# One call that turns a token block and gives its expert affinities, in a mixture-of-experts stage on one core

## The chip, the core and the metric

One Trainium2 chip, one core of it. The metric is the device time of one execution in microseconds, lower is better; the median of three runs is given. Engines: TensorE (PE, with PEld for its weight loads), VectorE (DVE), ScalarE (ACT), GpSimd (POOL) and SyncE (SP), which issues DMAs.

## The reference, cut to what matters

A two-layer decoder in float32 on 4 x 1024 tokens of 256 features. Each layer has attention, cross-attention and a feed-forward part, each followed by a layer norm. The change touches the feed-forward part of the first layer, a mixture of 8 experts in which each token goes to the one expert with the largest affinity:

```
x = input_features.reshape(-1, 256)
aff = x @ centroids.T                       # 4096 x 8
assign = argmax(aff, axis=1)
alpha = sigmoid(aff at assign)
h  = layernorm(x, ln_g[e], ln_b[e])         # e = the token's expert
h  = relu(h @ w1[e].T + b1[e])              # 256 -> 1024
ye = x + h @ w2[e].T + b2[e]                # 1024 -> 256
out = alpha * ye + (1 - alpha) * x
x = layernorm(x + out)
```

## The kernel before, in words

The token stream X lies in SBUF as 128 partitions x 2 halves of the features x 4096 tokens. The program is a row of stages: delta attention, gated cross-attention, the expert stage, a recurrence, cross-attention and a feed-forward stage. Each stage is made of phases; a phase writes one instruction list for each engine, synchronised by semaphores, and ends in a barrier of all engines. There is no planner: each engine's order is the order written.

The expert stage (`expert_stage`, L1342) has four phases.

Phase A (L1376 to L1438) turns the stream to token-major form and computes the affinities, in 8 tiles of 512 tokens, as a loop of four passes with two tiles each. For a tile, ScalarE copies X into one staging buffer XS (L1403); PE transposes its 8 blocks of 128 x 128 into PSUM (L1417) and then multiplies the same 8 blocks with the centroids (8 columns) into a PSUM tensor for all tokens (L1420); ScalarE copies the turned tile to XTM (L1405); VectorE makes bn_stats of its four groups of 128 tokens (L1433). ScalarE's next staging copy waits until PE has finished with XS (`turned`). Behind the loop VectorE makes 32 bn_aggr (L1438). PE starts when four small tensors have landed (L1409). Meanwhile SP issues four small DMAs, and then the experts' weights as 8 DMAs of W1 (L1391) and 8 of W2 (L1393), 1 MB each, that are waited for only in phase C.

Phase B (L1441 to L1569) sorts the tokens by expert. VectorE runs a serial chain in which nearly each operation waits for the one before (`then`, L1516): the affinities' copy (L1523), the one-hot of the largest (to L1529), a wait for two matmuls on PE that count them (L1509, L1510; `counted`), a scan over the 32 token groups, the number of 128-row blocks of each expert, the list of each block's expert (L1550 to L1553), and each token's position in the sorted order (L1555 to L1562). ScalarE takes a square root (L1501) and the sigmoid (L1503). Then, for each of the 32 token groups, VectorE normalises it into one of four buffers (L1568) and POOL scatters it to DRAM by an indirect DMA (L1493).

Phase C runs a loop over 40 blocks of 128 sorted rows with the experts' weights picked by the block list. It ends with VectorE's bias and the store of each block. Phase D gathers the rows back, and adds, norms and turns them.

Of the kernel before, what the change touches and what calls it, by code (L numbers as in the profile page):

```python
# [7 lines left out]
P = 128  # L8
D = 256
C2 = D // P  # L10
# [3 lines left out]
NT = 512  # L14
TILES = TOK // NT
# [5 lines left out]
ALU = mybir.AluOpType  # L21
ACT = mybir.ActivationFunctionType
AX = mybir.AxisListType
ds = bass.ds
# [1317 lines left out]
def expert_stage(nc, X, ones_mean, ident, w, sorted_in, sorted_out, zeros_written):  # L1342
    EX, FF = 8, 1024
    KF = FF // P
    CH = TOK // P
    TC = NT // P
    BLOCKS = (TOK + EX * (P - 1)) // P
    BLOCKS += BLOCKS % 2
    with Phase(nc, "moe") as ph:
        W1 = ph.sb("W1", [P, EX, C2, FF])  # L1350
        W2 = ph.sb("W2", [P, EX, KF, D])
        XTM = ph.sb("x_tokens", [P, CH, D])
        stage_buf = ph.sb("stage_buf", [P, 2 * NT])
        XS = stage_buf[:].rearrange("p (c t) -> p c t", c=C2)
        NTM = stage_buf[:].rearrange("p (r d) -> p r d", r=4)
        cent = ph.sb("cent", [P, C2, EX])
        stats = ph.sb("stats", [P, CH, 6])
        MV = ph.sb("mean_var", [P, CH, 2])
        std = ph.sb("std", [P, CH])
# [8 lines left out]
        ps_aff = ph.ps("ps_aff", [P, CH, EX])  # L1368
# [7 lines left out]
        with Phase(nc, "moeA") as pa:  # L1376
            ps_x = [pa.ps(f"ps_x{b}", [P, TC, D]) for b in range(2)]
            staged = pa.sem("staged")
            turned = pa.sem("turned")
            copied = pa.sem("copied")  # L1380
            stats_done = pa.sem("stats_done")
            block = pa.block()

            @block.sync
            def _(sp):
                sp.dma_start(cent[:], w["L0_ffn_centroids"].rearrange("(c p) e -> p c e", p=P)).then_inc(small_loaded, 16)
                sp.dma_start(ln_g[:], w["L0_ffn_ln_g"]).then_inc(small_loaded, 16)
                sp.dma_start(ln_b[:], w["L0_ffn_ln_b"]).then_inc(small_loaded, 16)
                sp.dma_start(b1[:], w["L0_ffn_b1"]).then_inc(small_loaded, 16)
                for e in range(EX):  # L1390
                    sp.dma_start(W1[:, e, :, :], w["L0_ffn_w1"][e].rearrange("(c p) f -> p c f", p=P)).then_inc(w1_loaded, 16)  # L1391
                for e in range(EX):
                    sp.dma_start(W2[:, e, :, :], w["L0_ffn_w2"][e].rearrange("(c p) f -> p c f", p=P)).then_inc(w2_loaded, 16)  # L1393

            @block.scalar
            def _(act):
                act.sem_inc(turned, 1)
                act.sem_inc(copied, 2)
                with act.Fori(0, TILES // 2) as i:
                    for h in range(2):  # L1400
                        n = i * 2 + h
                        act.wait_ge(turned, n + 1)
                        nc.scalar.activation(XS, X[:, :, ds(n * NT, NT)], ACT.Copy).then_inc(staged, 1)  # L1403
                        act.wait_ge(turned, n + 2)
                        nc.scalar.activation(XTM[:, ds(n * TC, TC), :], ps_x[h][:], ACT.Copy).then_inc(copied, 1)  # L1405

            @block.tensor
            def _(pe):
                pe.wait_ge(small_loaded, 16 * 4)  # L1409
                with pe.Fori(0, TILES // 2) as i:  # L1410
                    for h in range(2):
                        n = i * 2 + h
                        pe.wait_ge(staged, n + 1)
                        pe.wait_ge(copied, n + 1)
                        for k in range(TC):
                            for c in range(C2):
                                nc.tensor.transpose(ps_x[h][:, k, P * c:P * c + P], XS[:, c, P * k:P * k + P], ident[:])  # L1417
                        for k in range(TC):
                            for c in range(C2):
                                mm = nc.tensor.matmul(ps_aff[:, ds(n * TC + k, 1), :].rearrange("p k e -> p (k e)"),  # L1420
                                                      XS[:, c, P * k:P * k + P], cent[:, c, :],
                                                      start=(c == 0), stop=(c == C2 - 1))
                        mm.then_inc(turned, 1)

            @block.vector
            def _(dve):
                nc.vector.memset(epsb[:], EPS)
                with dve.Fori(0, TILES // 2) as i:
                    for h in range(2):
                        n = i * 2 + h  # L1430
                        dve.wait_ge(copied, n + 3)
                        for k in range(TC):
                            ins = nc.vector.bn_stats(stats[:, ds(n * TC + k, 1), :].rearrange("p k s -> p (k s)"),  # L1433
                                                     XTM[:, ds(n * TC + k, 1), :].rearrange("p k d -> p (k d)"))
                        ins.then_inc(stats_done, 1)
                dve.wait_ge(stats_done, TILES)
                for j in range(CH):
                    nc.vector.bn_aggr(MV[:, j, :], stats[:, j, :])  # L1438


        with Phase(nc, "moeB") as pb:  # L1441
# [56 lines left out]
            @block.scalar  # L1498
            def _(act):
                act.wait_ge(step, 1)  # L1500
                nc.scalar.activation(std[:], MV[:, :, 1], ACT.Sqrt, bias=epsb[:, 0:1]).then_inc(std_done, 1)  # L1501
                act.wait_ge(step, 2)
                nc.scalar.activation(alpha[:], MAXV, ACT.Sigmoid).then_inc(alpha_done, 1)  # L1503

# [8 lines left out]
            def _(dve):  # L1513
                n = [0]

                def then(ins):  # L1516

                    n[0] += 1
                    ins.then_inc(step, 1)
                    dve.wait_ge(step, n[0])  # L1520

                dve.wait_ge(consts, 5)
                then(nc.vector.tensor_copy(AFF, ps_aff[:]))  # L1523
# [5 lines left out]
                nc.vector.tensor_tensor(OH, EQ, BEST.unsqueeze(2).to_broadcast([P, CH, EX]), ALU.is_equal).then_inc(onehot_done, 1)  # L1529
                dve.wait_ge(counted, 1)  # L1530
# [14 lines left out]
                while s < EX:  # L1545
# [4 lines left out]
                then(nc.vector.tensor_tensor(LES, ends.unsqueeze(1).to_broadcast([P, BLOCKS, EX]),  # L1550
                                             block_no.unsqueeze(2).to_broadcast([P, BLOCKS, EX]), ALU.is_le))
                then(nc.vector.tensor_reduce(BE, LES, AX.X, ALU.add))
                then(nc.vector.tensor_scalar(block_expert[:], BE, float(EX - 1), None, ALU.min))  # L1553

# [7 lines left out]
                nc.vector.tensor_copy(pos[:], POSF).then_inc(pos_done, 1)  # L1562
                dve.wait_ge(std_done, 1)
                then(nc.vector.reciprocal(rstd[:], std[:]))
                for j in range(CH):
                    if j >= 4:
                        dve.wait_ge(scattered[j % 4], 16 * (j // 4))
                    nc.vector.tensor_scalar(NTM[:, j % 4, :], XTM[:, j, :], MV[:, j, 0:1], rstd[:, j:j + 1],  # L1568
                                            ALU.subtract, ALU.mult).then_inc(normed, 1)  # L1569


        with Phase(nc, "moeC") as pc:
# [6 lines left out]
            ps_r = ps_aff[:].rearrange("p j e -> p (j e)").rearrange("p (c t) -> p c t", c=C2)  # L1579
# [1559 lines left out]
```

## Time and profile before

| | us |
|---|---|
| median of the three runs | 3561.56 (3553.67 to 3562.92) |
| profiled execution, its own time | 3563.42 |
| its span | 3560.8 |
| phase A, in the span | 1329.5 to 1395.36 |
| phase B up to the positions | 1395.36 to 1410.2 |
| phase B, scatter, to the first issue of phase C | 1410.2 to 1457.5 |

The span is what the profiler sees from first to last instruction. All points of time are microseconds from the start of the span. Over the whole span PE is busy 69%, VectorE 50%, ScalarE 33% and POOL 11%.

### The profile page before, as it was taken

The numbers are of one execution on the slowest core, as the hardware profiler recorded it, in microseconds if no ns is written. First come the engines' busy times: TensorE is split into PE (matmuls) and PEld (weight loads), VectorE is DVE, ScalarE is ACT, GpSimd is POOL, SyncE is SP. The second block draws the span as 40 slices with busy tenths as digits, with TensorE's granted clock in tenths as the row PEclk, the third lists the DMA queues.
The fourth block names the chain that finished last, engine by engine and source line by source line (L and its number), as shares of the span: only waits on it lengthen the run. The fifth ranks groups of instructions, "written<-read, shape, count | busy, mean of one in ns | idle before, by whom it ended". The sixth has DMA issues, their size and how long they took to land. (4 is left out here: it accounts for less than half of the span.)

```text
span 3560.8 us, 77094 instructions
## 1 busy us (share of the span) xinstructions
PE 2445.2 (69%) x33266; PEld 1526.6 (43%) x33267; DVE 1781.0 (50%) x2424; ACT 1164.7 (33%) x1565; POOL 377.9 (11%) x243
## 2 busy tenths in 40 slices
PE   5752277875768864588865964666666476885997
PEld 2322166865334434366643533444444333442443
DVE  4671622258337653111124349888888234674122
ACT  3652122552435542133322541111111054442232
POOL 2771000000002111200022000000000000221000
PEclk9875598786979985799986986655555588897999
DMA  3224243100100005100012342111110110000001
GB/s 115 92 79 114 51 119 75 52 1 5 43 18 1 1 10 205 50 28 28 29 40 62 140 143 56 41 41 41 52 28 16 60 47 15 1 1 26 0 0 47
DMA packets 190361, 175.63 MB, mean 49 GB/s; under 512 B 26624, under 2 KB 162384, under 8 KB 189296
## 3 DMA queue, kind: packets, MB, share of 16 engines
q1 hardware_dynamic: 186992, 162.79, 14.8%
q0 software_dynamic: 3072, 8.39, 0.7%
q8 instruction: 247, 4.05, 0.5%
q14 instruction: 50, 0.41, 0.0%
HBM read 101.90 MB, written 69.21 MB: 48 GB/s over the span
## 5 line engine op out<-in xcount | busy, mean ns | idle before, releaser
L442 PE MATMUL recB_ps_scan<-recB_R,recB_ZT 32*32 32x16 f32 x8192 | 111.0, 229 | 163.0 <-DVE recB_R L630 114.6
L1640 PE MATMUL moeC_ps_h<-moe_W,top_x_stream 128*128 x320 | 150.0, 612 | 44.4 <-ACT top_x_stream L1691 44.4
L442 PEld LDWEIGHTS recB_ps_scan<-recB_R,recB_ZT 32*32 32x32 f32 x8192 | 102.1, 155 | 172.4 <-issue 165.7
L1739 DVE TENSOR_TENSOR top_x_stream<-moeC_ps_y,top_x_stream 128x256 f32<-128x256 f32 x40 | 17.0, 425 | 287.6 <-PE moeC_ps_y L1659 287.6
L586 DVE TENSOR_TENSOR recB_prod<-recB_aq,recB_decayed 128x1920 f32<-128x1920 f32 (+14 forms) x120 | 147.8, 1232 | 24.2 <-PE recB_ps_e L406 12.1
L406 PE MATMUL recB_ps_e<-recB_prod,recB_pick_head 128*32 128x224 f32 (+7 forms) x2048 | 124.4, 409 | 49.8 <-DVE recB_prod L586 41.8
L1659 PE MATMUL moeC_ps_y<-moe_W,top_x_stream 128*128 x640 | 146.4, 382 | 2.6 <-ACT top_x_stream L1704 2.6
L538 ACT ACTIVATE recB_U<-recB_ps_scan 128x256 f32<-128x256 f32 x64 | 24.5, 383 | 359.7 <-PE recB_ps_scan L442 359.7
L1659 PEld LDWEIGHTS moeC_ps_y<-moe_W,top_x_stream 128*128 128x128 f32 x640 | 122.7, 192 | 36.5 <-issue 21.5
L2915 PE MATMUL ffn_ps_h<-top_x_stream,ffn_w_fc 128*128 (+1 forms) x256 | 114.2, 600 | 0.6 <-DVEq L3010 0.6
L406 PEld LDWEIGHTS recB_ps_e<-recB_prod,recB_pick_head 128*32 128x32 f32 x2048 | 75.8, 157 | 87.5 <-issue 68.3
L2925 PE MATMUL ffn_ps_y<-ffn_H,ffn_w_pr 128*128 128x512 f32 x256 | 111.2, 592 | 0.0
L454 PE MATMUL recB_ps_scan<-recB_U,recB_KT 16*32 16x32 f32 x4096 | 62.2, 240 | 67.2 <-issue 42.7
L1640 PEld LDWEIGHTS moeC_ps_h<-moe_W,top_x_stream 128*128 128x128 f32 x320 | 58.3, 192 | 112.6 <-issue 112.6
L1691 ACT ACTIVATE top_x_stream<-moe_ps_aff,moe_ln_b,moe_ln_g 128x128 f32<-128x128 f32 x80 | 32.2, 453 | 202.1 <-PE moe_ps_aff L1630 202.1
L2544 PE MATMUL delC_ps_y<-delC_T,delC_win 96*128 96x128 f32 x512 | 80.7, 329 | 20.8 <-DVE delC_Y L2661 18.4
L932 POOL MEMSET xp_head_mask<- 128x8 f32 x1 | 0.1, 104 | 868.5 <-POOLq L43 868.5
L948 POOL TENSOR_TENSOR xg_PN<-xg_E,xg_RIN 128x1024 f32<-128x1024 f32 x32 | 61.7, 1928 | 257.1 <-DVE xg_RIN L1304 257.1
L2544 PEld LDWEIGHTS delC_ps_y<-delC_T,delC_win 96*128 96x128 f32 x512 | 76.3, 239 | 24.1 <-DVE delC_Y L2661 19.9
L454 PEld LDWEIGHTS recB_ps_scan<-recB_U,recB_KT 16*32 16x32 f32 x4096 | 50.1, 132 | 81.5 <-issue 57.2
L948 POOL TENSOR_TENSOR xp_PN<-xp_E,xp_RIN 128x1024 f32<-128x1024 f32 x32 | 66.0, 2062 | 167.8 <-DVE xp_RIN L1304 167.8
L524 ACT ACTIVATE recB_M<-recB_ps_e 128x56 f32<-128x56 f32 (+15 forms) x248 | 31.3, 237 | 150.1 <-PE recB_ps_e L406 150.1
(495 smaller groups left out, 5705.4 us busy)
## 6 DMA issues: line engine op xcount, KB each, us to landing
moe_W<-in_L_ffn_w SPq DMA_DIRECT2D x16, 1024.0 KB
sorted_in<-top_zeros SPq DMA_DIRECT2D x1, 5120.0 KB, 27.6
top_x_stream<-sorted_in SPq DMA_DIRECT2D x40, 128.0 KB, 2.1
sorted_out<-top_x_stream SPq DMA_DIRECT2D x40, 128.0 KB, 1.7
top_x_stream<-in_x SPq DMA_DIRECT2D x1, 4096.0 KB
del_vb<-delA_vb SPq DMA_DIRECT2D x8, 512.0 KB, 2.7
del_q<-delA_y_q SPq DMA_DIRECT2D x8, 512.0 KB, 3.5
del_k<-delA_y_k SPq DMA_DIRECT2D x8, 512.0 KB, 4.3
```

Of the source, the lines that this page charges most:

```text
L406: mm = nc.tensor.matmul(out[rows32(2 * odd + a)], pick_head[:, b, :], two[:, :, C2 * b + a, :, odd, 0:CH - d], start=(b == 0), stop=(b == ...
L442: mm = nc.tensor.matmul(ps_U[rows32(b), a, 64 * e + HD * i:64 * e + HD * i + HD], ZT[rows32(2 * odd + a), c // 2, :, 16 * e + 4 * i + b], ...
L454: mm = nc.tensor.matmul(ps_S[rows32(i), b, :].rearrange("p (e a v) -> p e a v", e=2, a=C2)[:, :, a, :], KT[g % 2][rows16(b), c, P * a + 32 ...
L524: mv = nc.scalar.activation(flat[:, :, first:first + (2 * CH + 1) * (CH - 1 - d) + 1:2 * CH + 1], src[:, d - d0, z, :, 0:CH - d], ACT.Copy)
L586: nc.vector.tensor_tensor(out[:, :, :, 0:L], both(aq_in[q][:])[:, :, :, d:CH], decayed[:, :, 0:L].unsqueeze(1).to_broadcast([P, 2, HB * CU ...
L948: nc.gpsimd.tensor_tensor(by_head(PN[:, g % 2, :]), by_head(E[:, g % 2, :]), RIN[:, g % 2, :].unsqueeze(2).to_broadcast([P, HEADS, KEYS]), ...
L1640: mm = nc.tensor.matmul(ps_h[q][:, 512 * n:512 * n + 512], rowsT[:, q, c, :], W1[:, ds(e, 1), c, 512 * n:512 * n + 512].rearrange("p e f - ...
L1659: mm = nc.tensor.matmul(ps_y[:], hidT[:, q, k, :], W2[:, ds(e, 1), k, :].rearrange("p e d -> p (e d)"), start=(k == 0), stop=(k == KF - 1))
L1691: ins = nc.scalar.activation(rowsT[:, q, c, :], ps_r[:, c, :], ACT.Identity, scale=ln_g[:, ds(e, 1), c:c + 1].rearrange("p e c -> p (e c)" ...
L2544: mm = nc.tensor.matmul(ps_y[g % 2][:, j, :], win[0:WIN, UNIT * (u % HALF_UNITS) + d, :], T[u % 2][0:WIN, d, :, :].rearrange("p f l -> p ( ...
L2915: mm = nc.tensor.matmul(ps_h[m % 4][:], w_fc[:, c, P * m:P * m + P], X[:, c, ds(i * NT, NT)], start=(c == 0), stop=(c == C2 - 1))
L2925: mm = nc.tensor.matmul(ps_y[c][:], w_pr[:, m, P * c:P * c + P], H[:, m, :], start=(m == 0), stop=(m == KF - 1))
```

## The change

Phase A: the staging copy goes. The stationary operand is the token block as before, now read straight from X, and the moving operand is a tensor `turner` of 136 columns: the identity beside the centroids. One ordinary matmul a block and half gives 128 turned columns and 8 columns of a partial affinity. PSUM holds a tile as 8 groups of 136 columns in three banks, double buffered; ScalarE copies the turned columns out in two instructions, VectorE reads the partial affinities in two. VectorE's statistics of a tile come behind the affinities of the next. The loop is written out for all 8 tiles. PE waits for the centroids and the identity's copy alone, and SP waits for the three other small tensors behind its last issue.

Phase B: the first operation adds the two partial affinities. The 32 bn_aggr stand between the one-hot and the wait for the counts; the square root comes behind them and behind the sigmoid. The block list is made in front of the fifth normalising operation. In phase C the PSUM tensor of the turned rows is one of its own (`ps_r`) in place of the affinities' old one.

```diff
-        XS = stage_buf[:].rearrange("p (c t) -> p c t", c=C2)
-        cent = ph.sb("cent", [P, C2, EX])
+        turner = ph.sb("turner", [P, C2, P + EX])
+        part_aff = ph.sb("part_aff", [P, CH, C2, EX])
-        ps_aff = ph.ps("ps_aff", [P, CH, EX])
...
-            ps_x = [pa.ps(f"ps_x{b}", [P, TC, D]) for b in range(2)]
+            SLOTS = 3
+            WIDE = P + EX
+            ps_x = [pa.ps(f"ps_x{b}", [P, SLOTS, NT]) for b in range(2)]
...
-                sp.dma_start(cent[:], w["L0_ffn_centroids"].rearrange("(c p) e -> p c e", p=P)).then_inc(small_loaded, 16)
+                sp.dma_start(turner[:, :, P:WIDE], w["L0_ffn_centroids"].rearrange("(c p) e -> p c e", p=P)).then_inc(cent_loaded, 16)
...
+                sp.wait_ge(small_loaded, 16 * 3)
+
+            whole = lambda ps: ps[:, 0:2, 0:SLOTS * WIDE].rearrange("p s (q v) -> p s q v", v=WIDE)
+            rest_of = lambda ps: ps[:, 2, 0:2 * WIDE].rearrange("p (q v) -> p q v", v=WIDE)
+            @block.tensor
+            def _(pe):
+                pe.wait_ge(cent_loaded, 16)
+                pe.wait_ge(ident_copied, 1)
+                for n in range(TILES):
+                    if n >= 2:
+                        pe.wait_ge(copied, n - 1)
+                        pe.wait_ge(aff_read, n - 1)
+                    for q in range(TC * C2):
+                        k, c = divmod(q, C2)
+                        s, v = divmod(q, SLOTS)
+                        mm = nc.tensor.matmul(ps_x[n % 2][:, s, WIDE * v:WIDE * v + WIDE], X[:, c, NT * n + P * k:NT * n + P * k + P], turner[:, c, :],
+                                              start=True, stop=True)
+                    mm.then_inc(turned, 1)
...
-                        act.wait_ge(turned, n + 1)
-                        nc.scalar.activation(XS, X[:, :, ds(n * NT, NT)], ACT.Copy).then_inc(staged, 1)
-                        act.wait_ge(turned, n + 2)
-                        nc.scalar.activation(XTM[:, ds(n * TC, TC), :], ps_x[h][:], ACT.Copy).then_inc(copied, 1)
...
+                for n in range(TILES):
+                    act.wait_ge(turned, n + 1)
+                    flat = XTM[:, TC * n:TC * n + TC, :].rearrange("p k d -> p (k d)")
+                    nc.scalar.activation(flat[:, 0:2 * SLOTS * P].rearrange("p (s q d) -> p s q d", s=2, q=SLOTS), whole(ps_x[n % 2])[:, :, :, 0:P], ACT.Copy)
+                    nc.scalar.activation(flat[:, 2 * SLOTS * P:].rearrange("p (q d) -> p q d", q=2), rest_of(ps_x[n % 2])[:, :, 0:P], ACT.Copy).then_inc(copied, 1)
...
-                for j in range(CH):
-                    nc.vector.bn_aggr(MV[:, j, :], stats[:, j, :])
+                nc.vector.tensor_copy(turner[:, :, 0:P], ident[:].unsqueeze(1).to_broadcast([P, C2, P])).then_inc(ident_copied, 1)
+
+                def affinities(n):
+                    dve.wait_ge(copied, n + 1)
+                    flat = part_aff[:, TC * n:TC * n + TC].rearrange("p k c e -> p (k c) e")
+                    nc.vector.tensor_copy(flat[:, 0:2 * SLOTS, :].rearrange("p (s q) e -> p s q e", s=2), whole(ps_x[n % 2])[:, :, :, P:])
+                    nc.vector.tensor_copy(flat[:, 2 * SLOTS:, :], rest_of(ps_x[n % 2])[:, :, P:]).then_inc(aff_read, 1)
...
+                for n in range(TILES):
+                    affinities(n)
+                    if n:
+                        statistics(n - 1)
+                statistics(TILES - 1)
...
-                act.wait_ge(step, 1)
-                nc.scalar.activation(std[:], MV[:, :, 1], ACT.Sqrt, bias=epsb[:, 0:1]).then_inc(std_done, 1)
                 act.wait_ge(step, 2)
                 nc.scalar.activation(alpha[:], MAXV, ACT.Sigmoid).then_inc(alpha_done, 1)
+                act.wait_ge(step, 6)
+                nc.scalar.activation(std[:], MV[:, :, 1], ACT.Sqrt, bias=epsb[:, 0:1]).then_inc(std_done, 1)
...
-                then(nc.vector.tensor_copy(AFF, ps_aff[:]))
+                then(nc.vector.tensor_tensor(AFF, part_aff[:, :, 0, :], part_aff[:, :, 1, :], ALU.add))
...
+                for j in range(CH):
+                    ins = nc.vector.bn_aggr(MV[:, j, :], stats[:, j, :])
+                then(ins)
                 dve.wait_ge(counted, 1)
...
-                then(nc.vector.tensor_tensor(LES, ends.unsqueeze(1).to_broadcast([P, BLOCKS, EX]),
-                                             block_no.unsqueeze(2).to_broadcast([P, BLOCKS, EX]), ALU.is_le))
-                then(nc.vector.tensor_reduce(BE, LES, AX.X, ALU.add))
-                then(nc.vector.tensor_scalar(block_expert[:], BE, float(EX - 1), None, ALU.min))
...
                 for j in range(CH):
+                    if j == 4:
+                        blocks()
                     if j >= 4:
                         dve.wait_ge(scattered[j % 4], 16 * (j // 4))
...
-            ps_r = ps_aff[:].rearrange("p j e -> p (j e)").rearrange("p (c t) -> p c t", c=C2)
+            ps_r = pc.ps("ps_r", [P, C2, P])
```

`blocks()` holds the three removed block-list operations, unchanged. `statistics(n)` holds the four bn_stats of tile n.

## Rows read from the trace of the kernel before

**Rows 1.** Busy time by stretch: from:to, length, each engine, granted clock, DMA share.
```profile
core 0: us, PE busy (x) PEld busy (x) DVE busy (x) ACT busy (x) POOL busy (x), PEclk, DMA share, GB/s
1329.50:1395.36 65.86, 41.44 (x192) 40.71 (x192) 13.51 (x65) 15.85 (x16) 0.00 (x0) 0.50 0.73 256
1395.36:1410.20 14.84, 2.07 (x4) 1.17 (x4) 10.80 (x38) 3.12 (x4) 0.81 (x5) 0.50 0.21 71
1410.20:1457.50 47.30, 0.00 (x0) 0.00 (x0) 13.49 (x33) 0.00 (x0) 31.05 (x32) 0.50 0.25 89
```

**Rows 2.** In order of time, phase A's start: start, length, engine, line, operation [idle before].
```profile
1329.55 0.38 SPq L1386 DMA_DIRECT2D moe_cent<-in_L_ffn_centroids  x1
...
1333.02 1.94 PE L1417 MATMUL moeA_ps_x<-top_ident,moe_stage_buf 128*128 128x128 f32 x8 [8.40 <-DMA moe_b<-in_L_ffn_b]
...
1334.76 3.42 PE L1420 MATMUL moe_ps_aff<-moe_cent,moe_stage_buf 128*128 128x8 f32 x16
...
1339.02 30.95 SPq L1393 DMA_DIRECT2D moe_W<-in_L_ffn_w  x8
1339.24 1.05 ACT L1403 ACTIVATE moe_stage_buf<-top_x_stream 128x1024 f32 x1
1339.64 1.41 DVE L1433 BATCH_NORM_STATS2 moe_stats<-moe_x_tokens  x4 [9.95 <-ACT moe_x_tokens L1405]
...
1340.35 1.97 PE L1417 MATMUL moeA_ps_x<-top_ident,moe_stage_buf 128*128 128x128 f32 x8 [2.17 <-ACT moe_stage_buf L1403]
```

**Rows 3.** In order of time, the border of phases A and B.
```profile
1392.47 2.22 DVE L1438 BATCH_NORM_AGGREGATE moe_mean_var<-moe_stats 128x2 f32<-128x6 f32 x32
1395.36 0.34 SPq L1475 DMA_DIRECT2D top_x_stream<-in_L_ffn_b  x1
```

**Rows 4.** Busy time by stretch, while the experts' weights come.
```profile
1340.00:1350.00 10.00, 7.49 (x36) 7.40 (x36) 2.45 (x8) 2.26 (x3) 0.00 (x0) 0.50 1.02 410
1370.00:1375.00 5.00, 4.92 (x24) 4.82 (x23) 0.39 (x2) 0.00 (x0) 0.00 (x0) 0.50 1.10 348
1375.00:1380.00 5.00, 2.92 (x15) 2.92 (x15) 1.41 (x4) 1.97 (x2) 0.00 (x0) 0.50 0.61 192
```

**Rows 5.** In order of time, VectorE's first operation behind the counting matmuls.
```profile
1401.18 0.42 DVE L1532 COPY top_x_stream<-moeB_ps_tot 128x256 f32<-128x256 f32 x1 [2.17 <-PE moeB_ps_tot L1510]
```

**Rows 6.** In order of time, phase C's start: PE's first matmul, two 512-column weight loads.
```profile
1459.82 0.66 PE L1630 MATMUL moe_ps_aff<-top_ident,top_x_stream 128*128 128x128 f32 x2 [58.68 <-DMA top_x_stream<-sorted_in]
...
1462.61 0.34 PEld L1640 LDWEIGHTS moeC_ps_h<-moe_W,top_x_stream 128*128 128x128 f32 x1 [0.52 <-issue]
1463.46 0.34 PEld L1640 LDWEIGHTS moeC_ps_h<-moe_W,top_x_stream 128*128 128x128 f32 x1 [0.52 <-issue]
```

**Rows 7.** Costliest groups of the page: busy us, mean ns | idle before, releaser.
```profile
L538 ACT ACTIVATE recB_U<-recB_ps_scan 128x256 f32<-128x256 f32 x64 | 24.5, 383 | 359.7 <-PE recB_ps_scan L442 359.7
```

**Rows 8.** In order of time, VectorE: block list's first operation, and the one behind it.
```profile
1406.06 0.49 DVE L1550 TENSOR_TENSOR top_x_stream<-top_x_stream 128x320 f32<-128x320 f32 x1
...
1407.33 0.17 DVE L1555 TENSOR_TENSOR top_x_stream<-top_x_stream 128x8 f32<-128x8 f32 x1
```

**Rows 9.** In order of time, the scatter: POOL's second issue, VectorE's fifth normalising operation.
```profile
1413.51 0.96 POOL L1493 DMA_INDIRECT sorted_in<-moe_stage_buf,moe_pos  x1 [0.30 <-issue]
1414.69 0.41 DVE L1568 TENSOR_SCALAR moe_stage_buf<-moe_x_tokens,moe_mean_var,moe_rstd 128x256 f32<-128x256 f32 x1 [2.82 <-DMA sorted_in<-moe_stage_buf,moe_pos]
```

**Rows 10.** Program's start in order of time; a DMA issue: KB, us to landing.
```profile
12.00 0.28 POOL L3067 TENSOR_SCALAR_AFFINE_SELECT top_ident<-top_ident 128x128 f32<-128x128 f32 x1 [10.99 <-issue]
...
16.06 8.26 SPq L1928 DMA_DIRECT2D delA_q<-in_L_attn_Wq  x1
...
sorted_in<-top_zeros SPq DMA_DIRECT2D x1, 5120.0 KB, 27.6
```

**Rows 11.** Groups by line, ScalarE's table loads: busy us, mean ns | idle before.
```profile
L2961 ACT ACT_TABLE_LOAD x8 | 10.3, 1283 | 140.9 <-PE ffn_ps_h L2915 140.9
...
L1815 ACT ACT_TABLE_LOAD x1 | 1.3, 1283 | 8.8 <-PEq L43 8.8
```

More of the change, by code:

```diff
@@ L1376, in expert_stage @@
         with Phase(nc, "moeA") as pa:
[L1377 to L1378 removed]
+            SLOTS = 3
+            WIDE = P + EX
+            ps_x = [pa.ps(f"ps_x{b}", [P, SLOTS, NT]) for b in range(2)]
+            cent_loaded = pa.sem("cent_loaded")
+            ident_copied = pa.sem("ident_copied")
             turned = pa.sem("turned")
             copied = pa.sem("copied")
+            aff_read = pa.sem("aff_read")
             stats_done = pa.sem("stats_done")
@@ L1395, in _ @@
             @block.scalar
             def _(act):
[L1397 to L1401, printed above, removed]
-                        act.wait_ge(turned, n + 1)
-                        nc.scalar.activation(XS, X[:, :, ds(n * NT, NT)], ACT.Copy).then_inc(staged, 1)
-                        act.wait_ge(turned, n + 2)
-                        nc.scalar.activation(XTM[:, ds(n * TC, TC), :], ps_x[h][:], ACT.Copy).then_inc(copied, 1)
@@ L1407, in _ @@
[L1407 to L1423, printed above, removed]
+                for n in range(TILES):
[3 more added lines that the diff above has]
+                    nc.scalar.activation(flat[:, 2 * SLOTS * P:].rearrange("p (q d) -> p q d", q=2), rest_of(ps_x[n % 2])[:, :, 0:P], ACT.Copy).then_inc(copied, 1)
@@ L1427, in _, with statistics @@
                 nc.vector.memset(epsb[:], EPS)
[L1428 to L1436, printed above, removed]
-                for j in range(CH):
-                    nc.vector.bn_aggr(MV[:, j, :], stats[:, j, :])
+                nc.vector.tensor_copy(turner[:, :, 0:P], ident[:].unsqueeze(1).to_broadcast([P, C2, P])).then_inc(ident_copied, 1)
[4 more added lines that the diff above has]
+                    nc.vector.tensor_copy(flat[:, 2 * SLOTS:, :], rest_of(ps_x[n % 2])[:, :, P:]).then_inc(aff_read, 1)
+                def statistics(n):
+                    for k in range(TC):
+                        ins = nc.vector.bn_stats(stats[:, TC * n + k, :], XTM[:, TC * n + k, :])
+                    ins.then_inc(stats_done, 1)
+                for n in range(TILES):
[3 more added lines that the diff above has]
+                statistics(TILES - 1)
         with Phase(nc, "moeB") as pb:
@@ L1562, in _, with blocks @@
                 nc.vector.tensor_copy(pos[:], POSF).then_inc(pos_done, 1)
+                def blocks():
+                    then(nc.vector.tensor_tensor(LES, ends.unsqueeze(1).to_broadcast([P, BLOCKS, EX]),
+                                                 block_no.unsqueeze(2).to_broadcast([P, BLOCKS, EX]), ALU.is_le))
+                    then(nc.vector.tensor_reduce(BE, LES, AX.X, ALU.add))
+                    then(nc.vector.tensor_scalar(block_expert[:], BE, float(EX - 1), None, ALU.min))
                 dve.wait_ge(std_done, 1)
```

## The prediction

> **What bounds the kernel now.** The program is six stages in a row, so the page's shares over the whole span say little; the expert stage must be read by itself. I read, in this order: the busy time by stretch, the instructions in order of time through two token tiles, the same view at the border between the first two parts of the expert stage, the DMA share there, and the counting and scatter parts.
>
> The first part of the expert stage runs from 1329.5 to 1395.36 us of the span (65.9 us), the counting part to 1410.2 (14.8 us), the scatter to 1457.5 (47.3 us); the granted TensorE clock is 0.50 in all of it, the 1.2 GHz level [rows 1]. In the first part no engine is full: PE is busy 41.4 us of 65.9, ScalarE 15.9, VectorE 13.5. What sets its length is a ring: ScalarE copies a tile into the one staging buffer (1.05 us), PE transposes it (8 records) and multiplies it with the centroids (16 records), and only then may ScalarE overwrite the buffer. One turn is the distance of two transposes' starts, 1340.35 - 1333.02 = 7.33 us, of which PE works 1333.02 to 1338.18 = 5.16 us and is idle for 2.17 until the next staging copy is done [rows 2]. Eight turns are 58.7 us. Behind them come a last copy, four bn_stats and the 32 bn_aggr (2.22 us to 1394.69), and 0.67 us later the counting part starts [rows 3].
>
> Beside it SP issues the 16 MB of expert weights. Its last issue ends at 1339.02 + 30.95 = 1369.97 [rows 2]: the queue is full and issues go at the data's pace. The DMA share is 1.10 until 1375 and 0.61 in the five microseconds after, so the last byte comes near 1375 + 5 x 0.61 / 1.10 = 1377.8 [rows 4]. Today both lie under the ring and cost nothing. If the ring goes, they are what is late next.
>
> **The change, part by part.**
>
> *Start.* PE waits for the centroids alone, the first of the four small DMAs, instead of all. The first one's issue ended at 1329.93 and PE, which waited for the last, started at 1333.02 [rows 2]; the start lies between, and I take the middle, 1331.5. The added copy of the identity (256 elements a partition, like the 0.42 us row of [rows 5]) starts at about 1329.7 on an idle VectorE and is done before that. The first staging copy (1.05 us, done before that wait ended) goes with no gain of its own.
>
> *PE a tile.* Eight calls with 136 moving columns in place of 8 transposes and 8 calls with 8 columns. An ordinary f32 call is two records (16 records for 8 calls of the centroid line, 8 for 8 transposes [rows 2]), so 16 records of 136 columns. The trace has none of that width at the low level. The nearest rows: 512 columns at the same level follow each other in 1463.46 - 1462.61 = 0.85 us with the weight load beneath them [rows 6], 1.66 ns a column, hence 0.226 us for 136; 8-column records follow in 3.42 / 16 = 0.214 us, which is the weight load alone; transposes of 128 columns follow in (1334.76 - 1333.02) / 8 = 0.218 us. These three agree that load and stream overlap and the longer counts: 0.227 us, 3.63 us a tile. The upper bound is that they add up at this width, 0.214 + 0.227 = 0.441 us, 7.06 us a tile; the lower is what half of 0.227 gives if the granted clock rises to the 2.4 GHz level, since PE no longer stops between tiles, 1.8 us a tile. I take 3.63: the transpose row is only 8 columns away.
>
> *Who else could pace the loop.* ScalarE: one copy of 768 and one of 256 columns; 1.05 us is a copy of 1024 [rows 2], 0.38 one of 256 from PSUM [rows 7], so at most 1.43 us. VectorE: two tiny PSUM reads (at most 0.42 each, the price of 256 elements [rows 5]) and four bn_stats (1.41) [rows 2]: at most 2.25. Both fit under 3.63, and with two PSUM buffers PE never waits for them. Even at the high clock the turn would be no longer than 2.25.
>
> *End of the first part.* PE ends at 1331.5 + 8 x 3.63 = 1360.5; then ScalarE 1.43, VectorE's two reads 0.84 and four bn_stats 1.41: 1364.2. SP's last weight issue ends at 1369.97, untouched by the change, and every phase ends in a barrier of all engines. So the first part is now bound by SP, with 5.8 us to spare for PE. SP's new wait for the three small tensors stands behind its last issue, nothing is queued after it, and they landed by 1333.02: nothing. With the same 0.67 us to the next part it starts at 1370.64, against 1395.36: **24.7 us saved.** The PE saving itself is cut: 5.8 us of it buys nothing.
>
> *Counting part.* The first operation is an add of 256 elements for a copy of 256: equal at 0.42. The 32 bn_aggr (2.22 us [rows 3]) now stand where VectorE waits 2.17 us for PE's counting matmuls [rows 5]; with their own semaphore round about +0.1 us. If the cover were gone they would cost 2.2, as they do today. ScalarE's square root moves behind them, to about 6 us after the part's start, with its result needed only behind the positions, at 14.8 less 1.3: even a 1.28 us table load behind it is hidden. The three block-list operations leave the chain: 1407.33 - 1406.06 = 1.27 us saved [rows 8]. They return before the fifth normalising operation, where VectorE sits idle for 2.82 us until the first scatter has landed [rows 9]: 1.27 fits. Without that cover they would cost 1.27 at most; POOL's issues at 0.96 + 0.30 us each pace this part, with nothing but "issue" between them [rows 9]. Their readers come 45 us later. Sum of this part: -1.27 + 0.1 = **-1.2 us**.
>
> *What is overlapped newly.* The counting part now begins while 7 us of weights are still coming. Its engines touch no DMA until the first scatter, at the earliest behind the positions at 1370.6 + 14.8 - 1.2 = 1384.2, 6 us after the loads' end; the 1 MB bias broadcast is queued behind the loads (SP may wait to issue it, with nothing of this part behind it) and is needed only by the expert loop. The scatter, the expert loop and all later stages are unchanged, and PE is idle for the same 58.7 us before the expert loop [rows 6], so its clock starts from the same low level.
>
> *Sum.* 24.7 + 1.2 = 25.9 us. The profiled execution took 3563.4 us (span 3560.8 and 2.6 around it): 3537.5. The median of the runs shown is 1.9 us lower, 3561.6; from that 3535.7. I say **3536**. A difference under 0.3% (10.7 us) can't be told from none here.
>
> **The rivals.**
>
> *Loads hold the barrier or what follows it until they have landed.* If the phase's end waited for the DMAs in flight, or an engine's next instructions came late while the DMA engines are full, the counting part would begin at 1377.8 + 0.7 = 1378.5 instead of 1370.6: gain 18, time 3544. Against: at the program's start SP issues a 5 MB store that lands 27.6 us later, and the next phase starts at 16.06, right through it. For: in that same full stretch POOL sat for 10.99 us with "issue" as its only reason before its operation at 12.00 [rows 10], and the changed loop is written out, some 280 PE instructions instead of a loop over two tiles. A written-out loop under full DMA engines does not occur in the stage now, so no row settles it; an 11 us halt in PE's loop, with 5.8 to spare, costs 5.2 and gives 3541. I take the group as one. 12%.
>
> The Trainium skill, "Runtime: NRT & Kernel Launch", section on instruction fetch mechanics, says that an engine refills its instructions in 16 KiB blocks by its own DMA queue, mostly hidden, and that a taken branch out of the loaded blocks stalls. By that rule the written-out loop costs nothing and this rival falls to the barrier alone; POOL's 10.99 us [rows 10] is not explained by it, and that is why I keep the chance.
>
> *Weight load and stream add up at 136 columns.* 16 x 0.441 = 7.06 us a tile, PE ends at 1331.5 + 56.5 = 1388.0, the part at 1391.7, the next starts at 1392.4: gain 3.0 + 1.2 = 4.2, time 3557. PE, not the buffer, would be the bound. The 128-column transposes at 0.218 us speak against it [rows 2]. 5%.
>
> *SP gets through earlier.* The issue pace is the data's; if the loads ran at the 410 GB/s of the first stretch rather than the 348 of the last [rows 4], the end would come 4 to 5 us sooner, 3531. Nothing removed here used DMA. 5%.
>
> *Slower.* ScalarE now enters the expert loop with the square root's table set active instead of the sigmoid's. Inside a loop a table load is paid at each pass: the last stage's Gelu line has 8 of them at 1.28 us [rows 11]. If Identity and Relu needed different sets from there, each of the 40 blocks would load one ahead of the copy that PE waits for: 40 x 1.28 = 51.3 us, net +25.4, time 3587. It would decide from the first block on. Against: the last part of the expert stage alternates square root and copies with a single load [rows 11]. 3%.
>
> The Trainium skill, "ScalarE: Activation LUTs", on table sets, says that cheap functions such as relu, copy and identity are in every set. By that rule this rival is nothing; the trace agrees as far as copy after square root goes.
>
> **How the numbers follow.** Forecast 3536: 75%. Loads or fetch hold: 12%. Adding up: 5%. SP earlier: 5%. Slower: 3%. Faster by over 0.3%: the first, second and fourth, 92%; within: 5%; slower: 3%. The range takes in the rival at 3544 with the spread of the runs shown (some 4 us to either side) and, below, SP's earlier end with the same: 3525 to 3548. The adding-up case and the slower one stay outside.
>
> **What would show it.** In the changed profile: starts of PE's tiles 3.6 us apart (7.1: the third case; 2: the clock rose); PE done well before SP's last issue near 1370; the counting part's first operations within 1 us of that issue's end; bn_aggr between the one-hot and the totals without moving the latter; no block-list operation before the positions; the scatter still 1.27 us a piece, and the stretch from there to the end of the expert stage unchanged. The prediction is wrong if the first part ends with PE or VectorE as the last engine, if the counting part starts only when the DMA share falls, or if the expert loop shows table loads.

## The result and the profile after

The changed kernel took 3535.18 us (median of four runs, 3533.37 to 3543.7) against 3561.52 (median of four); the ratio is 0.993 with an interval of 0.9916 to 0.9945. The medians differ by 26.3 us; the forecast was 3536.

Single executions of one kernel differ by up to 14 us. Much of it can be found in stages that the change does not touch: the recurrence's middle phase alone took 709.9 us in the profiled execution of before and 715.4 in that of after, with the same code, and between 706.1 and 715.7 in the eleven kernels profiled here. So experiments with a single execution are read by the lengths of phases, taken between the first SP issues of one phase and the next:

| phase, us | before | after | difference | forecast |
|---|---|---|---|---|
| A | 65.81 | 42.09 | -23.72 | -24.7 |
| B | 62.14 | 61.21 | -0.93 | -1.2 |
| C and D | 447.86 | 446.65 | -1.2 | 0 |
| expert stage | 575.81 | 549.95 | -25.86 | -25.9 |

The expert stage ends with the first issue of the recurrence, in the kernel before and in the one after:

```profile
1905.36 0.39 SPq L113 DMA_DIRECT2D recA_Wk<-in_L_attn_Wk  x1
1878.42 0.39 SPq L113 DMA_DIRECT2D recA_Wk<-in_L_attn_Wk  x1
```

A record below is one instruction as the profiler wrote it down. The busy time by stretch in the kernel after (length, each engine, granted clock, DMA share, GB/s), phase A, a piece of its loop, phase B to the positions, then the scatter; these answer to [rows 1]:

```profile
core 0: us, PE busy (x) PEld busy (x) DVE busy (x) ACT busy (x) POOL busy (x), PEclk, DMA share, GB/s
1328.47:1370.56 42.09, 17.51 (x128) 17.31 (x128) 13.11 (x50) 8.69 (x16) 0.00 (x0) 0.70 0.99 350
1340.00:1345.00 5.00, 5.00 (x45) 5.00 (x44) 4.41 (x16) 3.12 (x6) 0.00 (x0) 1.00 1.03 410
1370.56:1384.23 13.67, 2.07 (x4) 1.17 (x4) 11.79 (x67) 3.12 (x4) 0.81 (x5) 0.50 0.68 232
1384.23:1431.77 47.54, 0.00 (x0) 0.00 (x0) 14.54 (x36) 0.00 (x0) 31.30 (x32) 0.50 0.25 88
```

PE's busy time in phase A fell from 41.4 to 17.5 us, the DMA share rose from 0.73 to 0.99: phase A is now as long as its weights take to issue. In order of time, phase A of the kernel after, answering to [rows 2, 3]:

```profile
1328.47 0.38 SPq L1389 DMA_DIRECT2D moe_turner<-in_L_ffn_centroids  x1
...
1330.21 17.51 PE L1413 MATMUL moeA_ps_x<-moe_turner,top_x_stream 128*128 128x136 f32 x128 [6.67 <-DMA moe_turner<-in_L_ffn_centroids]
...
1337.96 31.73 SPq L1396 DMA_DIRECT2D moe_W<-in_L_ffn_w  x8
...
1342.20 0.81 ACT L1422 ACTIVATE moe_x_tokens<-moeA_ps_x 128x768 f32<-128x768 f32 x1 [0.77 <-PE moeA_ps_x L1413]
...
1344.05 0.81 ACT L1422 ACTIVATE moe_x_tokens<-moeA_ps_x 128x768 f32<-128x768 f32 x1 [0.77 <-PE moeA_ps_x L1413]
...
1349.08 2.71 DVE L1438 BATCH_NORM_STATS2 moe_stats<-moe_x_tokens 128x6 f32<-128x256 f32 x8
1370.56 2.09 SPq L1482 DMA_DIRECT2D top_x_stream<-in_L_ffn_b  x1
...
1370.59 0.15 POOL L1486 IOTA top_x_stream<- 128x8 f32 x1 [73.51 <-POOLq L43]
```

The 128 matmul records run as one piece without a gap. A turn is 1344.05 - 1342.20 = 1.85 us, 0.116 us a record, half of the 0.227 forecast: the clock rose from 0.50 to 1.00, the 2.4 GHz level, within the first tiles. VectorE is done at 1351.79. Then nothing happens on any compute engine for 18 us, until SP's last weight issue ends at 1337.96 + 31.73 = 1369.69; 0.87 us later phase B starts. The DMA share behind the border:

```profile
1370.60:1375.00 4.40, 0.73 (x2) 0.64 (x3) 3.32 (x19) 2.76 (x3) 0.80 (x5) 0.50 1.10 348
1375.00:1380.00 5.00, 1.34 (x4) 0.53 (x2) 4.65 (x34) 0.32 (x1) 0.00 (x0) 0.50 0.88 323
```

So phase B starts and works with the DMA engines full (1.10): here the phase's end did not wait for the DMAs in flight, and VectorE's written-out chain did not halt beside them.

Phase B of the kernel after in order of time, answering to [rows 5, 8, 9]:

```profile
1374.13 2.21 DVE L1538 BATCH_NORM_AGGREGATE moe_mean_var<-moe_stats 128x2 f32<-128x6 f32 x32
...
1376.45 0.42 DVE L1542 COPY top_x_stream<-moeB_ps_tot 128x256 f32<-128x256 f32 x1
...
1385.82 0.48 DVE L1570 TENSOR_TENSOR top_x_stream<-top_x_stream 128x320 f32<-128x320 f32 x1
1385.93 1.54 POOL L1500 DMA_INDIRECT sorted_in<-moe_stage_buf,moe_pos  x1 [14.46 <-DVE moe_stage_buf L1582]
...
1387.78 0.96 POOL L1500 DMA_INDIRECT sorted_in<-moe_stage_buf,moe_pos  x1 [0.30 <-issue]
1389.04 0.41 DVE L1582 TENSOR_SCALAR moe_stage_buf<-moe_x_tokens,moe_mean_var,moe_rstd 128x256 f32<-128x256 f32 x1 [2.00 <-DMA sorted_in<-moe_stage_buf,moe_pos]
```

The bn_aggr fill the wait for the counts, with 0.07 us over (the copy has no wait left). The block list stands in VectorE's gap, but POOL's first issue, which runs beside it, took 1.54 us; in the kernel before it took 1.31.

### The profile page after: what moved, and what is told of

It is laid out like the page before. It is cut to its first block and busy times, and to the rows that moved or that the text cites. A ratio compares the mean times of both kernels' runs of the same rounds, so it can differ in the third digit from the quotient of the medians.

```text
span 3542.0 us, 76815 instructions
## 1 busy us (share of the span) xinstructions
PE 2423.4 (68%) x33202; PEld 1506.2 (43%) x33203; DVE 1782.9 (50%) x2441; ACT 1157.2 (33%) x1564; POOL 377.9 (11%) x243
## 5 line engine op out<-in xcount | busy, mean ns | idle before, releaser
L406 PE MATMUL recB_ps_e<-recB_prod,recB_pick_head 128*32 128x32 f32 (+7 forms) x2048 | 125.2, 415 | 46.8 <-DVE recB_prod L586 39.9
L1705 ACT ACTIVATE top_x_stream<-moeC_ps_r,moe_ln_b,moe_ln_g 128x128 f32<-128x128 f32 x80 | 32.2, 453 | 198.2 <-PE moeC_ps_r L1644 198.2
```

Source lines behind the costliest of these rows:

```text
L406: mm = nc.tensor.matmul(out[rows32(2 * odd + a)], pick_head[:, b, :], two[:, :, C2 * b + a, :, odd, 0:CH - d], start=(b == 0), stop=(b == ...
L1705: ins = nc.scalar.activation(rowsT[:, q, c, :], ps_r[:, c, :], ACT.Identity, scale=ln_g[:, ds(e, 1), c:c + 1].rearrange("p e c -> p (e c)" ...
```

## The experiments

The theory: once the ring of the staging buffer is gone, SP's weight issue alone sets phase A, and PE, ScalarE and VectorE have some 18 us to spare. The rivals: PE's records set it; the end of the loads or the written-out code holds the border; the gain came from VectorE's tail.

**Without the staging copy, two calls a block (e1).** In the kernel before; everything but the copy and its waits stays.

```diff
-                        pe.wait_ge(staged, n + 1)
-                        pe.wait_ge(copied, n + 1)
+                    if n >= 2:
+                        pe.wait_ge(copied, n - 1)
...
-                                nc.tensor.transpose(ps_x[h][:, k, P * c:P * c + P], XS[:, c, P * k:P * k + P], ident[:])
+                            nc.tensor.transpose(ps_x[n % 2][:, k, P * c:P * c + P], blk(k, c), ident[:])   # blk: from X
```

> Kernel before, with the staging copy alone taken out of phase A: transposes and centroid calls stay two calls a block, both read X directly, written-out loop, PE waits for all four small tensors; bn_aggr still behind the loop, phase B as before. Theory (the weights' issue on SP bounds phase A once the ring is gone): PE has 24 records a tile, at the high clock near 0.12 us each, 23 us for the loop, at the low clock 5.2 x 8 = 41 us; in the first case phase A is 42.1 us from SP's first issue to phase B's first, as in the changed kernel, and the merged call bought nothing but slack; whole time near 3536 to 3538. Rival (the number of PE records sets phase A): 42 + 8 x (24 - 16) x 0.12 = 50 us or more, 3544.

Measured: phase A 49.12 us, phase B 62.17. The loop of this kernel by stretch, and two tiles of it in order of time:

```profile
1332.00:1371.00 39.00, 39.00 (x189) 39.00 (x187) 9.84 (x28) 7.17 (x7) 0.00 (x0) 0.50 1.05 378
```

```profile
1336.63 1.95 PE L1408 MATMUL moeA_ps_x<-top_ident,top_x_stream 128*128 128x128 f32 x8
...
1338.37 3.42 PE L1411 MATMUL moe_ps_aff<-moe_cent,top_x_stream 128*128 128x8 f32 x16
...
1341.64 1.95 PE L1408 MATMUL moeA_ps_x<-top_ident,top_x_stream 128*128 128x128 f32 x8
```

The clock did not rise, so both expectations missed: the theory's 42.1 us asked for the high clock, and the rival's 50, though near in size, priced its extra records at the high clock. What came is the low-clock case that the expectation named, 41 us for the loop. PE is busy in 39.0 of 39.0 us and the clock stays at 0.50 all the time, so a tile takes 1341.64 - 1336.63 = 5.01 us and the loop 40 us; with VectorE's tail behind it PE bounds phase A. Taking out the ring (with the loop written out, as this edit does) gives 65.8 - 49.1 = 16.7 us; the rest of the change in phase A gives 7.0 more.

**The same loop with more and other records (e9).** The same kernel with each transpose written as an ordinary matmul by the identity.

```diff
-                            nc.tensor.transpose(ps_x[n % 2][:, k, P * c:P * c + P], blk(k, c), ident[:])
+                            nc.tensor.matmul(ps_x[n % 2][:, k, P * c:P * c + P], blk(k, c), ident[:], start=True, stop=True)
```

> The kernel without staging copy and with two calls a block, its transposes now ordinary matmuls by the identity (two records each, 128 columns) in place of the transpose form (one record): 32 records a tile. It asks what kept the clock at the low level in that kernel, where PE was never idle. If the transpose form held it down, the clock rises here and a tile takes 32 x 0.115 = 3.7 us, phase A near 42 to 44 us. If the 8-column calls hold it down, it stays at 0.50: 32 x 0.214 = 6.9 us a tile, phase A 64 us, time near 3562. A mixture (the clock rising in part) would lie between.

Measured: phase A 42.17 us. By stretch, and two pieces in order of time:

```profile
1340.00:1345.00 5.00, 5.00 (x35) 5.00 (x34) 0.00 (x0) 0.29 (x1) 0.00 (x0) 0.72 1.00 392
1345.00:1350.00 5.00, 5.00 (x48) 5.00 (x47) 1.85 (x6) 1.76 (x2) 0.00 (x0) 1.00 1.03 418
```

```profile
1344.53 2.03 PE L1408 MATMUL moeA_ps_x<-top_ident,top_x_stream 128*128 128x128 f32 x16
1346.40 1.85 PE L1411 MATMUL moe_ps_aff<-moe_cent,top_x_stream 128*128 128x8 f32 x16
1348.11 2.03 PE L1408 MATMUL moeA_ps_x<-top_ident,top_x_stream 128*128 128x128 f32 x16
```

The clock rises within the first tile and stays at 1.00. Twice the turning records and the same centroid records, 32 instead of 24 a tile, take 1348.11 - 1344.53 = 3.58 us instead of 5.01; the 8-column calls go at the high level as well. Of the two cases in the expectation the first came. But the edit changed two things, the form of the turning records and their number (8 to 16 beside 16 of 8 columns), and it does not say which of them lifted the clock.

The form alone does not hold the clock down. The Trainium skill, "TensorE: Matmul & The Clock Gate", Part 4 on the transpose in PE, says that the full clock does not engage for transpose-mode. The delta stage of the kernel before has both kinds of record by themselves, ordinary ones of 20 columns (L2510) and then transposes in that form (L2519). In order of time, then by stretch:

```profile
625.91 27.75 PE L2510 MATMUL delC_build<-delC_gate_w,top_x_stream 128*128 128x20 f32 x128
653.50 3.63 PE L2519 MATMUL delC_build<-top_ident,del_values 128*96 128x128 f32 x16
...
660.96 1.08 PE L2519 MATMUL delC_build<-top_ident,del_values 128*96 128x128 f32 x8 [0.66 <-ACT delC_win L2564]
```

```profile
626.00:653.00 27.00, 27.00 (x127) 27.00 (x126) 0.00 (x0) 0.90 (x2) 0.00 (x0) 0.50 0.02 7
660.00:665.00 5.00, 3.01 (x24) 2.26 (x23) 0.00 (x0) 5.00 (x4) 0.00 (x0) 1.00 1.02 439
```

The ordinary 20-column records stayed at 0.50 for 27 us in which PE was never idle. Behind them transposes, and nothing else on PE, went at 1.00: eight in 1.08 us, where eight took 1.95 in e1. In each of the eleven traces at least 215 of the 256 transposes of that line ran at 1.00. So here the measurement decides against the sentence on transpose-mode, and an ordinary form is not enough for the high clock either. What kept e1's mix at 0.50 stays open; e1's loop with each transpose issued twice would part number from form. What e9 does show is that the merged call is not the only way: with SP as the bound two ordinary calls a block do as well as one.

**The merged call with the ring kept (e2).** In the changed kernel:

```diff
+                    pe.wait_ge(staged, n + 1)
...
-                        ... X[:, c, NT * n + P * k:NT * n + P * k + P], turner[:, c, :],
+                        ... XS[:, c, P * k:P * k + P], turner[:, c, :],
...
+                    if n:
+                        act.wait_ge(turned, n)
+                    nc.scalar.activation(XS, X[:, :, NT * n:NT * n + NT], ACT.Copy).then_inc(staged, 1)
```

> Changed kernel with the staging copy and its ring put back (merged call, one staging buffer, phase B as changed). Theory (the ring is what held the loop): a turn is 2.17 us of PE idle plus 16 records; at the low clock 2.17 + 3.63 = 5.8 us, eight turns 46.4, phase A near 52 us, 10 us longer than in the changed kernel, 3545; if the clock rises in spite of the ring's gaps, 4.1 us a turn and SP bounds again at 42.1. Rival (fewer records is the gain): as the changed kernel, 42.1, at the low clock too.

Measured: phase A 49.31 us. In order of time:

```profile
1338.74 4.00 PE L1416 MATMUL moeA_ps_x<-moe_turner,moe_stage_buf 128*128 128x136 f32 x16 [2.12 <-ACT moe_stage_buf L1425]
...
1344.86 3.58 PE L1416 MATMUL moeA_ps_x<-moe_turner,moe_stage_buf 128*128 128x136 f32 x16 [2.12 <-ACT moe_stage_buf L1425]
```

The ring is back: 2.12 us of idle before every tile, a turn of 1344.86 - 1338.74 = 6.12 us, where 5.8 was expected; PE's 16 records took from 4.00 us down to 3.33 in tiles two to seven and 2.12 in the last, so the clock rose for a part of them only, and phase A lies between the two cases of the expectation (52 at the low clock, 42.1 at the high one). The rival (fewer records are the gain) gave 42.1 and falls. Each half alone leaves phase A near 49; together they get under SP's 42.

**Phase A's part alone (e3), phase B's part alone (e5).** The diffs are those of the change, cut at the phase's border; in e5 phase A keeps its ring, without the 32 bn_aggr in its tail.

> Changed kernel with phase B as before: the 32 bn_aggr behind phase A's loop, square root first, block list in the chain. Theory: phase A stays 42.1 us (2.2 us of bn_aggr end near 1354, 16 us before SP's last issue); phase B from its start to phase C's first issue is 62.1 us as before in place of 61.2; the whole 0.9 to 1.2 us longer than the changed kernel. Rival (the whole gain comes from what was moved out of VectorE's tail): phase A 44.3.

> Kernel before with phase B's part of the change alone: bn_aggr moved out of phase A's tail, square root behind them, block list before the fifth normalising operation; the ring of phase A as before. Theory: here the tail is on the path, so phase A is 2.2 us shorter, 63.6; phase B 61.2 (1.27 saved, 0.07 and 0.25 given back, the latter at POOL's first issue, 1.54 in place of 1.31 us); 3.1 us in all. Rival (phase B's edits are free of side effects): 60.9. A rival that they do nothing: 62.1.

Measured: e3 phase A 42.19, phase B 62.17; e5 phase A 63.69, phase B 61.32. Both within 0.15 us of what was expected. The bn_aggr are worth 2.1 us in the kernel before and nothing in phase A of the changed one, where they end well before SP's last issue. Phase B's edits are worth 0.8 to 1.0 us with either phase A.

**The block list later (e8).** In the changed kernel:

```diff
-                    if j == 4:
+                    if j == 8:
                         blocks()
```

> Changed kernel with the block list before the ninth normalising operation in place of the fifth. Theory (VectorE's two-input operations beside POOL's first issue stretch it by 0.23 us): the first issue is back at 1.31, phase B 61.0; the block list's 1.27 us at the ninth stands in a gap of 0.84 us but behind a ring with 2 us to spare, so no issue of POOL waits. Rival (the ring has no such spare): POOL waits about 0.4 us there and phase B is 61.4 or more. Rival (the stretch is not VectorE's doing): the first issue stays at 1.54.

Measured: phase B 60.96 us. POOL's first two issues:

```profile
1394.17 1.31 POOL L1500 DMA_INDIRECT sorted_in<-moe_stage_buf,moe_pos  x1 [14.46 <-DVE moe_stage_buf L1582]
1395.78 0.96 POOL L1500 DMA_INDIRECT sorted_in<-moe_stage_buf,moe_pos  x1 [0.30 <-issue]
```

The first issue is back at 1.31 and phase B is 0.25 us shorter; at the ninth place no issue of POOL is stretched or late. So the 0.23 us were the block list beside POOL's first issue. The Trainium skill, "GPSIMD Engine Reference", section on key points, names GpSimd's SBUF interfaces as shared with VectorE, with contention in instructions with two SBUF inputs. The list's first operation is one, and beside the first issue the trace fits. But in e8 the same operation ran beside POOL's sixth issue, and that took 0.96 us as ever:

```profile
1400.84 0.96 POOL L1500 DMA_INDIRECT sorted_in<-moe_stage_buf,moe_pos  x1 [0.30 <-issue]
1401.08 0.48 DVE L1570 TENSOR_TENSOR top_x_stream<-top_x_stream 128x320 f32<-128x320 f32 x1
```

So what makes the first issue alone open to it is not shown, nor which of the three operations stretched it.

**Every call twice (e6).** In the changed kernel:

```diff
+                        for _ in range(2):
                             mm = nc.tensor.matmul(ps_x[n % 2][...], X[...], turner[:, c, :], start=True, stop=True)
```

> Changed kernel with every matmul of phase A's loop issued twice into the same place (the result is the same): 32 records a tile. Theory (PE has some 18 us to spare under SP's weight issue): PE's loop takes 33 to 37 us in place of 17.5, ends before 1368, and phase A stays 42.1 us. Rival (PE's records are on the path): phase A grows by the 16 us that the records take, 58, time 3551.

Measured: phase A 42.08 us, 3535.32 in its one execution. In order of time:

```profile
1328.61 32.35 PE L1414 MATMUL moeA_ps_x<-moe_turner,top_x_stream 128*128 128x136 f32 x256 [6.74 <-DMA moe_turner<-in_L_ffn_centroids]
```

```profile
1336.20 31.81 SPq L1396 DMA_DIRECT2D moe_W<-in_L_ffn_w  x8
1368.88 2.09 SPq L1483 DMA_DIRECT2D top_x_stream<-in_L_ffn_b  x1
```

PE's loop is 14.8 us longer (32.35, just under the 33 to 37 expected), and the phase is not longer by a tenth of a microsecond. PE's slack is shown by itself.

**The weights of the second half issued in phase B (e4).** In the changed kernel:

```diff
-                for e in range(EX):
-                    sp.dma_start(W2[:, e, :, :], ...).then_inc(w2_loaded, 16)      # phase A
...
+                for e in range(EX):
+                    sp.dma_start(W2[:, e, :, :], ...).then_inc(w2_loaded, 16)      # phase B, ahead of the bias
```

> Changed kernel with the eight issues of W2 moved on SP from phase A to the start of phase B, ahead of the bias broadcast. Theory (SP's last issue ends phase A): phase A ends with VectorE's last bn_stats, 23.3 us after its start, so phase A is 24 us in place of 42.1; the loads still end near 1377 and overlap the first 11 us of the scatter, whose landings then take longer (up to 5 us given back); gain 13 to 18, 3517 to 3522. Rival (something else, an end of the loads or the written-out code, holds the border): phase A 42 or more and no gain, 3535.

Measured: 3524.9 us (3519.85 to 3533.42, four executions), ratio to the kernel before 0.991 (0.9886 to 0.9934). The median lies above the 3517 to 3522 expected; the phases do not: A and B together are 14.1 us shorter than in the changed kernel, where 13 to 18 stood. In order of time, the new border and two of POOL's waits:

```profile
1349.15 2.70 DVE L1436 BATCH_NORM_STATS2 moe_stats<-moe_x_tokens 128x6 f32<-128x256 f32 x8
1352.75 19.48 SPq L1481 DMA_DIRECT2D moe_W<-in_L_ffn_w  x8
...
1374.66 0.41 DVE L1582 TENSOR_SCALAR moe_stage_buf<-moe_x_tokens,moe_mean_var,moe_rstd 128x256 f32<-128x256 f32 x1 [5.45 <-DMA sorted_in<-moe_stage_buf,moe_pos]
1375.35 0.96 POOL L1500 DMA_INDIRECT sorted_in<-moe_stage_buf,moe_pos  x1 [1.91 <-DVE moe_stage_buf L1582]
...
1381.71 0.41 DVE L1582 TENSOR_SCALAR moe_stage_buf<-moe_x_tokens,moe_mean_var,moe_rstd 128x256 f32<-128x256 f32 x1 [3.28 <-DMA sorted_in<-moe_stage_buf,moe_pos]
1382.40 0.96 POOL L1500 DMA_INDIRECT sorted_in<-moe_stage_buf,moe_pos  x1 [2.23 <-DVE moe_stage_buf L1582]
```

Phase A is 1352.75 - 1328.51 = 24.2 us, ended by VectorE: SP's issue was the bound. Phase B is 64.9 in place of 61.2. The 3.7 us given back are POOL's waits for a buffer: five of its issues waited longer than the usual 0.30 us, by 3.75 us in all. Behind them stands VectorE, which waited 5.45 us for the first scatter's landing, where it is 2.00 in the changed kernel, and 3.28 for the fifth's, where it is 0.86. The median from a scatter's issue to its landing, in the changed kernel and in this one while the weights come:

```profile
sorted_in<-moe_stage_buf,moe_pos POOLq DMA_INDIRECT x11, 2.4
sorted_in<-moe_stage_buf,moe_pos POOLq DMA_INDIRECT x8, 6.2
```

**With eight scatter buffers (e7).** In e4's kernel:

```diff
+            RING = 8
+            ring = xf[:, 4096:4096 + RING * D].rearrange("p (r d) -> p r d", r=RING)
-                        dve.wait_ge(scattered[j % 4], 16 * (j // 4))
+                        dve.wait_ge(scattered[j % RING], 16 * (j // RING))
```

> The kernel with W2 issued in phase B, and eight scatter buffers in free space of the stream's tensor in place of four. Theory (what the late W2 gave back, 3.7 us, are scatter landings slowed by the weights, which a ring of four can't cover): POOL's issues stay at 1.26 us a piece through the overlap, phase B 61.3 in place of 64.9, phase A 24.2 unchanged, together 17.8 us less than the changed kernel, near 3518. Rival (the DMAs' own throughput is short, or the last landings are late anyway): phase B stays near 65.

Measured: 3517.24 us (3516.92 to 3524.38, four executions), ratio 0.9903 (0.9887 to 0.992) to the kernel before. Phase A 24.22, phase B 61.28. POOL in the stretch where it waited before:

```profile
1371.33 0.96 POOL L1502 DMA_INDIRECT sorted_in<-top_x_stream,moe_pos  x1 [0.31 <-issue]
1372.59 0.96 POOL L1502 DMA_INDIRECT sorted_in<-top_x_stream,moe_pos  x1 [0.30 <-issue]
1373.85 0.96 POOL L1502 DMA_INDIRECT sorted_in<-top_x_stream,moe_pos  x1 [0.30 <-issue]
```

Behind the first, the issues follow at 1.26 or 1.27 us, and one at 1.35. The landings were still slow:

```profile
sorted_in<-top_x_stream,moe_pos POOLq DMA_INDIRECT x11, 5.7
```

The deeper ring hid them, and the version beats both kernels: phases A and B together take 85.5 us, 17.8 less than in the changed kernel and 42.5 less than before. The medians, 3535.2 and 3517.2, differ by 18.0, but were taken on different chips; beside this kernel the one before took 3554.3.

## Why the prediction was right, point by point

*The bound.* Right, and it is the step that carries the result: the ring first, and behind it SP's weight issue. The border came 0.87 us after SP's last issue; e6 shows the slack on PE and e4 the bound by taking it away.

*Size of phase A.* 24.7 forecast, 23.72 measured. From SP's first issue to its last one's end took 1369.69 - 1328.47 = 41.22 us against 40.42 before, 0.8 more, and the border 0.87 in place of 0.67. "Untouched by the change" was off by the first amount; the W2 issues, in phase A, took 31.3 to 32.3 us in the seven kernels whose phase A is 42 to 49 us and 30.95 in the two where it is 64 or more (before, e5). Why is open.

*PE a tile.* This step failed, by a factor of two that cost nothing because SP bounds the phase either way: 3.63 us forecast, 1.85 measured. I chose the low level although PE no longer stops, as the centre of the estimate, and kept the high one as the lower end (1.8). Had the loop been the bound, the forecast would have been out by 14 us. The reason that it gave for a rise, a PE that no longer stops, is not enough: e1's PE does not stop either and stays at 0.50. So the lower end was right in size, not by its reason. That load and stream overlap held (0.116 us a record at the high level; 136 columns x 1.66 / 2 = 0.113).

*Other engines.* ScalarE was at work for 1.85 - 0.77 = 1.08 us a turn (at most 1.43 forecast), VectorE for about 1.6 (at most 2.25). Neither paced the loop, but at the high level VectorE has only a quarter of a microsecond left in each turn.

*Phase B.* 1.2 forecast, 0.93 measured. bn_aggr cost 0.07 where 0.1 stood. The block list was not free in VectorE's gap: it cost 0.23 to 0.25 us at POOL's first issue (e8). That cover was argued from VectorE's idle time alone, and POOL's side of it was missed.

*Phases C and D.* Forecast unchanged, measured 1.2 us shorter, all of it in phase C (388.85 to 387.61). That is no saving: the next phase, the recurrence's first, took 213.83 us before and 214.79 after, with the same code. The two go together in all eleven kernels: the changed one, e4, e6, e7 and e8 have phase C at 387.6 to 388.0 and the next phase at 214.7 to 214.9, the other six, e2 and e3 with the new phase C tensor among them, 388.6 to 389.2 and 213.8. The cause is open. From the stage's start to the end of that next phase the change saves 789.63 - 764.74 = 24.9 us.

*The rivals.* A barrier that waits for loads, or fetches that halt under them, fell: phase B ran through 7 us of full DMA engines, and PE's 128 records have no gap. Adding up of load and stream fell with 0.116 us a record. The table set did nothing: the expert loop has no table load. SP earlier by 4 to 5 us did not happen. One slip without effect: 3531 less the 4 us of spread is 3527, and the range's lower end stands at 3525.

*The total.* That it is this close is luck. The stage's -25.86 against -25.9 is closer than its terms: 1.0 too much in phase A, 0.3 in phase B, and 1.2 from phase C that nothing in the sum accounts for and of which the next phase takes back 1.0. And 3536 against a median of 3535.18 is closer than single executions of one kernel lie together (3533.37 to 3543.7).

## What to carry to other kernels

When a ring that paces a phase is taken out, look for what ran beside it unseen: here the queue engine's issue of weights, whose last issue and not last byte ended the phase, and which kept 18 of a possible 42 us (e4). An issue loop that stalls on a full queue belongs in the phase where that engine has nothing that others wait for; then give the transfers it will overlap enough buffers. And do not take the clock from how busy PE is, or PE's time from a count of records: PE was never idle in e1 nor in e9, yet 24 records took 5.01 us at the low level and 32 others 3.58 at the high one. Look up the granted clock of the nearest stretch that has the same kinds of record.

## What the runs showed of the hardware that was not expected

- A PE that was never idle stayed at the 1.2 GHz level for 39.0 us with 8 transposes and 16 ordinary 8-column records a tile (e1), and for 27 us with ordinary 20-column records alone (before). It reached 2.4 GHz with 16 ordinary 128-column and 16 ordinary 8-column records a tile (e9), and with transposes alone (before, L2519). So neither a gap nor the transpose form by itself explains the low level of e1.
- With DMA engines full (share 1.10), a scatter of 128 rows took 6.2 us from issue to landing in place of 2.4 (e4). VectorE's wait for the first rose from 2.00 to 5.45 us; eight buffers of 128 rows hid it, four did not.
- VectorE's block list beside POOL's first indirect DMA issue stretched that from 1.31 to 1.54 us; beside a later issue it stretched nothing (after, e8).
